# Layer 0 in split products from the fifth group on, earlier row loads, and one reduce at the end of a tile

## The diff under test

Seven things are done. (1) From group index 4 on, six of the seven products of layer 0 are split: ScalarE copies `z` into fp32r `zhi`, VectorE writes the rest `zlo`, and three fp32r matmuls replace one fp32 matmul; the weights are split once. The products are formed one group earlier than before. (2) `z` has one buffer instead of two. (3) The copies into `xbd` of a group stand behind the loads of the next group in the queue; group 0's are made by VectorE. (4) GpSimd makes three sums of 128x512 in a tile in place of four smaller ones, and VectorE one `tensor_reduce` over eleven slots in place of three `tensor_tensor`. (5) `contract_d` and the copy behind it stand one tile later, and `s_sb` has one buffer. (6) Gathers are spread anew. (7) The places in the order are new; the last quarter of `w1` is loaded by ScalarE's queue.

```diff
-Z_AFTER = (6, 7, 8, 9)
+WHOLE = 4
+HALVED = [1, 2, 3]
+Z_AFTER = [(8, 9, 10, 11), (6, 7, 8, 9), (0, 1, 2, 4)]
+Z_AHEAD_AFTER = [None, None, (14, 10, 12, 13), (14, 6, 10, 12)]
+ZHI_AHEAD_AFTER, ZHI_AFTER = [None, None, (None, 18, 21, None), (None, 13, 19, None)], (None, None, None, 1)
+ZLO_AFTER = (None, 0, 2, 4)
-L0_AT = (20, 22, 23, 25, 26, 28, 29)
-L0_AT_0 = (27, 29, 30, 32, 33, 35, 36)
+L0_AT = [(27, 29, 30, 32, 33, 35, 36), (20, 22, 23, 25, 26, 28, 29), (5, 8, 9, 12, 14, 16, 18), (4, 6, 8, 12, 14, 16, 18)]
-L2_AT, Z2_AFTER = 14, 8
-H1_AT, H1_AFTER = 17, 10
-H2_AT, H2_AFTER = 24, 14
-Y_AT, Y_AFTER = 31, 19
+L2_AT, Z2_AFTER = 20, 11
+H1_AT, H1_AFTER = 21, 12
+H2_AT, H2_AFTER = 23, 13
+Y_AT, Y_AFTER = 28, 17
...
+S_AT, S_OUT_AFTER = 6, 4
+SUM1_AFTER = 1
...
             # SyncE's queue, group g
-                    sp.wait_ge(l0_mm, piece(g - 2, len(pieces(g - 2)) - 1))
-                    sp.wait_ge(aux_mm, AUX["R" if g > 2 else "R half", g - 2] + 1)
+                    sp.wait_ge(aux_mm, AUX["R", g - 2, len(pieces(g - 2)) - 1] + 1)
                 sp.wait_ge(x_out, g * COPIES * 16)
                 sp.dma_start(a3[:, u, :], x_first(g, 0, GC)).then_inc(a3_in[u], 16)
-                for c, (lo, hi) in enumerate(PAIRS):
-                    for j in range(lo, hi):
-                        sp.dma_start(z[:, u, j, :], x_dram[g, COPIES * j:COPIES * j + KP, :]).then_inc(b_in[u][c], 16)
-                samples_apart(g)
+                for c in range(len(PAIRS)) if g <= WHOLE else HALVED + [0]:
+                    if g <= WHOLE or c == 0:
+                        sp.wait_ge(l0_mm, piece(g - 1, len(pieces(g - 1)) - 1))
+                    else:
+                        sp.wait_ge(zlo_done, zlo_step(g - 1, c))
+                    for j in range(*PAIRS[c]):
+                        sp.dma_start(z[:, j, :], x_dram[g, COPIES * j:COPIES * j + KP, :]).then_inc(b_in[u][c], 16)
+                if g > 1:
+                    samples_apart(g - 1)
...
             # ScalarE and VectorE
+                nc.scalar.activation(zhi[:, lo - 1:hi - 1, :], z[:, lo:hi, :], ACT.Copy).then_inc(zhi_done, 1)
+                nc.vector.tensor_tensor(zlo[:, lo - 1:hi - 1, :], z[:, lo:hi, :], zhi[:, lo - 1:hi - 1, :].bitcast(F32),
+                                        ALU.subtract).then_inc(zlo_done, 1)
-                nc.vector.tensor_tensor(v[:, 12:16, :], v[:, 12:16, :], v[:, 16:20, :], ALU.add).then_inc(dve_step, 1)
-                nc.vector.tensor_tensor(v[:, 12:12 + n, :], v[:, 12:12 + n, :], v[:, 20:20 + n, :], ALU.add).then_inc(dve_step, 1)
-                nc.vector.tensor_tensor(v[:, 0:4, :], v[:, 0:4, :], v[:, 12:16, :], ALU.add).then_inc(joined, 1)
+                # lo = 12 (8 in the last tile)
+                nc.vector.tensor_reduce(cur1[:, t % 2, :], v[:, lo:NSLOT, :].rearrange("p s m -> p m s"), AX.X,
+                                        ALU.add).then_inc(cur1_done, 1)
             # GpSimd
-                nc.gpsimd.tensor_tensor(v[:, 0:2, :], v[:, 0:2, :], v[:, 2:4, :], ALU.add).then_inc(pool_step, 1)
-                nc.gpsimd.tensor_tensor(cur1[:, t % 2, :], v[:, 0, :], v[:, 1, :], ALU.add).then_inc(cur1_done, 1)
+                nc.gpsimd.tensor_tensor(v[:, 12:16, :], v[:, 8:12, :], v[:, 12:16, :], ALU.add).then_inc(pool_step, 1)
             # TensorE, contract0
+                if g < WHOLE or c == 0:
+                    nc.tensor.matmul(cur0_ps[:, :], w0_sb[:, w], z[:, j, :], start=(j == 0), stop=(j == NJ - 1))
+                else:
+                    nc.tensor.matmul(cur0_ps[:, :], w0hi[:, w], zhi[:, i, :], start=False, stop=False)
+                    nc.tensor.matmul(cur0_ps[:, :], w0lo[:, w], zhi[:, i, :], start=False, stop=False)
+                    ins = nc.tensor.matmul(cur0_ps[:, :], w0hi[:, w], zlo[:, i, :], start=False, stop=(j == NJ - 1))
             # TensorE's loop
-                if t:
-                    contract_d(t - 1)
+                    if t >= 2 and q == S_AT:
+                        contract_d(t - 2)
```

More of the change, by code:

```diff
@@ L30 @@
 SLOTS = (GB + COPIES - 1) // COPIES
-HB = GB // 2
-HC = GC // 2
-HSLOTS = (HB + COPIES - 1) // COPIES
+FIRST = [(0, GT // 2), (GT // 2, GT)]
+FSLOTS = [((hi - lo) * TB + COPIES - 1) // COPIES for lo, hi in FIRST]
 NJ = (F1 // 2 + 1) // COPIES
@@ L42 @@
 NR = 6
+NPROD = 2
 NSLOT = sum(min(FQ, NF - FQ * q) for q in ACT_Q)
@@ L74, in pieces, with phase, before, z_step @@
 def pieces(g):
-    return [(0, GT // 2), (GT // 2, GT)] if g == 0 else [(0, GT)]
+    return FIRST if g == 0 else [(0, GT)]
+def phase(g, places):
+    return places[min(g, len(places) - 1)]
 def gathers(t):
[L81 to L86, removed]
+    def before(t):
+        first = (0, 4, 8, 11, 14, 18, 22, 26, 30, 34, 37, 41, 44)
+        return first[t] if t < len(first) else first[-1] + ((t - len(first) + 1) * SLOTS + GT - 1) // GT
+    return [(2 + i // SLOTS, i % SLOTS) for i in range(before(t), before(t + 1)) if 2 + i // SLOTS < NG]
+def z_step(g, c):
+    order = list(range(len(PAIRS))) if g < WHOLE else HALVED + [0]
+    return (g - 1 + len(FIRST)) * len(PAIRS) + order.index(c) + 1
+def zlo_step(g, c):
+    return (g - WHOLE) * len(HALVED) + HALVED.index(c) + 1
 def nth(g):
@@ L94, in slots @@
 def slots(g):
-    first = 2 * HSLOTS + (g - 1) * SLOTS if g else 0
-    return range(first, first + (SLOTS if g else 2 * HSLOTS))
+    first = sum(FSLOTS) + (g - 1) * SLOTS if g else 0
+    return range(first, first + (SLOTS if g else sum(FSLOTS)))
 def piece(g, i):
@@ L105, in aux_order @@
 def aux_order():
-    order = [("R", 0), ("R half", 0)]
+    order = [("R", 0, 0)]
     for t in range(NT):
@@ L111, in aux_order, with build @@
         for at in range(n * NQ, (n + 1) * NQ):
+            if g == 0:
+                order += [("R", 0, i) for i in range(1, len(FIRST)) if at == FIRST_R_AT[i]]
             if at == (R_AT if g else R_AT_0) and g + 1 < NG:
-                order.append(("R", g + 1))
+                order.append(("R", g + 1, 0))
             if turn is not None:
                 order += [(x, turn) for x, a in (("L2", L2_AT), ("H1", H1_AT), ("H2", H2_AT), ("Y", Y_AT)) if a == at]
-        if t:
-            order.append(("S", t - 1))
-    return {x: i for i, x in enumerate(order + [("S", NT - 1)])}
+            if t >= 2 and at % NQ == S_AT:
+                order.append(("S", t - 2))
+    return {x: i for i, x in enumerate(order + [("S", NT - 2), ("S", NT - 1)])}
 AUX = aux_order()
-def build(nc, ids0, ids, table, eye, w0a, w0b, w1, w2, dense_t, wt1, bt1, wt2, bt2, wt3, out):
+def build(nc, ids0, ids, table, eye, apart, w0a, w0b, w1, w2, dense_t, wt1, bt1, wt2, bt2, wt3, out):
     with ExitStack() as ctx:
@@ L150, in build @@
         w0_sb = sb("w0_sb", [KP, NJ * H])
+        z2t = sb("z2t", [P, P])
+        h1t = sb("h1t", [P, HID1 // P, P])
+        h2t = sb("h2t", [P, HID2 // P, P])
         ident = sb("ident", [KP, KP])
-        idx_raw = sb("idx_raw", [KP, 2, slots(NG - 1).stop], I32)
+        own = sb("own", [P, TB])
+        z0t = sb("z0t", [P, B])
+        idx_raw = z0t[0:KP, 0:2 * slots(NG - 1).stop].rearrange("p (a c) -> p a c", a=2).bitcast(I32)
         idx = sb("idx", [KP, slots(NG - 1).stop], I32)
-        eg = sb("eg", [KP, 2, 2 * HSLOTS * D])
+        eg = sb("eg", [KP, 2, slots(0).stop * D])
         a3 = sb("a3", [KP, 2, GC])
-        z = sb("z", [KP, 2, NJ, GC])
+        z = sb("z", [KP, NJ, GC])
+        zhi = sb("zhi", [KP, NJ - 1, GC], F32R)
+        zlo = sb("zlo", [KP, NJ - 1, GC], F32R)
+        w0hi = sb("w0hi", [KP, (NJ - 1) * H], F32R)
+        w0lo = sb("w0lo", [KP, (NJ - 1) * H], F32R)
         chi = sb("chi", [P, 2, GC], F32R)
@@ L184, in build @@
         padded = sem("padded")
[L185 to L188, removed]
+        first_gathered = [sem(f"first_gathered{i}") for i in range(len(FIRST))]
+        first_out = [sem(f"first_out{i}") for i in range(len(FIRST))]
+        first_a3_in = [sem(f"first_a3_in{i}") for i in range(len(FIRST))]
+        first_b_in = [[sem(f"first_b_in{i}_{c}") for c in range(len(PAIRS))] for i in range(len(FIRST))]
+        first_apart = sem("first_apart")
         gathered = [sem(f"gathered{i}") for i in range(2)]
@@ L196, in build @@
         z_done = sem("z_done")
+        w0hi_done = sem("w0hi_done")
+        w0lo_done = sem("w0lo_done")
+        zhi_done = sem("zhi_done")
+        zlo_done = sem("zlo_done")
         l0_mm = sem("l0_mm")
@@ L251, in samples_apart @@
                 u = g % 2
-                sp.wait_ge(aux_out, AUX["R" if g else "R half", g] + 1)
+                sp.wait_ge(aux_out, AUX["R", g, 0] + 1)
                 if g >= 2:
@@ L263, in _ @@
             sp.dma_start(ident[:, :], eye).then_inc(const_in, 16)
[L264 to L278, removed]
+            sp.dma_start(own[:, :], apart).then_inc(const_in, 16)
+            sp.dma_start(idx_raw[:, :, slots(0).stop:], ids).then_inc(rest_in, 16)
+            for i, (lo, hi) in enumerate(FIRST):
+                cols, m = slice(lo * P, hi * P), FSLOTS[i]
```

(187 more changed lines are left out.)

152 lines of the change are left out of this document (70 added, 82 removed).

## The computation

```python
x0 = xk = e                                    # (512, 39, 16)
for W in (f0, f1, f2):
    z = jnp.einsum('bfd,bgd->bfgd', x0, xk).reshape(b, f * g, d)
    cur = jnp.einsum('bpd,pm->bmd', z, W)      # (512, 128, 16)
    outs.append(cur); xk = cur
z = jnp.sum(jnp.concatenate(outs, axis=1), axis=-1)
h = relu(concat([z, dense_ctx]) @ W_top1 + b_top1); h = relu(h @ W_top2 + b_top2); y = h @ W_top3
```

## Baseline

| | us |
|---|---|
| median of the runs | 673.06 |
| profiled execution | 673.57 |
| its span | 671.8 |
| busy over the span: TensorE, VectorE, ScalarE, GpSimd | 652.2, 512.8, 460.8, 461.5 |
| of the 42 us from 436 to 478: TensorE, VectorE, ScalarE, GpSimd | 42.00, 36.20, 32.88, 34.29 |
| of the 60 us from 40 to 100: TensorE | 58.23 |
| copy of 128x1280 into `w1hi` on ScalarE, one | 1.272 |

### One profiled run, no edit

The page is one execution under the profiler, slowest core; times in us unless marked ns, Lnnn a source line. Parts: engine busy times, 40 slices in busy tenths (PEclk is TensorE's granted clock), DMA queues, the critical chain, the costliest instruction groups (busy, mean ns, idle before and its releaser), DMA issues.

```text
span 671.8 us, 10383 instructions
## 1 busy us (share of the span) xinstructions
PE 652.2 (97%) x2906; PEld 499.1 (74%) x2906; DVE 512.8 (76%) x1330; ACT 460.8 (69%) x1604; POOL 461.5 (69%) x437
## 2 busy tenths in 40 slices
PE   4899999999999999999999999999999999999998
PEld 3576768677797777768688686867779777777877
DVE  4389888889836788888883689888984678888880
ACT  3275869687745777869583595968774577786971
POOL 6788797978754587878783469797865468644540
PEclk9899999999999999999999999999999999999999
DMA  7528824050310321414140040504032032130000
GB/s 188 138 66 236 228 45 138 9 137 11 102 45 3 100 48 48 99 23 124 20 127 7 20 122 8 140 8 137 12 96 52 2 99 49 48 98 0 1 0 1
DMA packets 45967, 47.64 MB, mean 71 GB/s; under 512 B 17686, under 2 KB 30213, under 8 KB 45782
## 3 DMA queue, kind: packets, MB, share of 16 engines
q1 hardware_dynamic: 39279, 43.15, 23.1%
q0 software_dynamic: 5664, 1.38, 2.6%
q10 hardware_dynamic: 967, 2.46, 1.3%
HBM read 40.40 MB, written 5.24 MB: 68 GB/s over the span
## 4 chain that ended last, share of the span: by engine, by line
PE 93%; DMA 3%; SPq 1%; ACT 1%; POOL 1%; DVE 1%; issue 1%; ACTq 0%
PE ring L625 21%; PE ring L626 21%; PE ring L627 21%; PE cur_ps L664 14%; PE aux L683 5%; PE aux L677 5%; PE aux L695 2%; PE aux L643 1%; PE aux L700 1%; DMA eg<-tables,idx 1%; POOL eg L327 1%; PE cur_ps L652 1%; SPq L257 1%; DMA x_by_field<-eg 1%; DMA z<-x_by_field 1%
## 5 line engine op out<-in xcount | busy, mean ns | idle before, releaser
L373 ACT ACTIVATE prod<-ring,xr 128x128 f32<-128x128 f32 x1472 | 413.7, 375 | 128.5 <-PE ring L627 119.1
L522 DVE SCALAR_TENSOR_TENSOR prod<-ring,xr,prod 128x128 f32<-128x128 f32 x1024 | 285.9, 343 | 108.6 <-PE ring L627 87.8
L625 PE MATMUL ring<-w1hi,chi 128*128 128x512 f32 (+1 forms) x640 | 304.5, 476 | 0.9 <-DVE clo L508 0.9
L626 PE MATMUL ring<-w1lo,chi 128*128 128x512 f32 (+1 forms) x640 | 249.6, 390 | 0.0
L627 PE MATMUL ring<-w1hi,clo 128*128 128x512 f32 (+1 forms) x640 | 249.6, 390 | 0.0
L327 POOL DMA_INDIRECT eg<-tables,idx x177 | 191.5, 1082 | 48.9 <-issue 48.1
L625 PEld LDWEIGHTS ring<-w1hi,chi 128*128 128x128 f32 x640 | 120.5, 188 | 49.6 <-issue 22.1
L626 PEld LDWEIGHTS ring<-w1lo,chi 128*128 128x128 f32 x640 | 121.0, 189 | 47.6 <-issue 21.6
L627 PEld LDWEIGHTS ring<-w1hi,clo 128*128 128x128 f32 x640 | 120.3, 188 | 25.9
L336 POOL TENSOR_TENSOR prod<-prod 128x512 f32<-128x512 f32 x64 | 94.5, 1477 | 51.6 <-DVE prod L522 51.5
L339 POOL TENSOR_TENSOR prod<-prod 128x512 f32<-128x512 f32 x64 | 88.2, 1379 | 43.0 <-DVE prod L522 39.2
(11 more groups left out here) (65 smaller groups left out, 238.1 us busy)
## 6 DMA issues: line engine op xcount, KB each, us to landing
z<-x_by_field SPq DMA_DIRECT2D x105, 240.0 KB, 5.2
a<-x_by_field SPq DMA_DIRECT2D x15, 240.0 KB
x_by_field<-eg SPq DMA_DIRECT2D x30, 110.0 KB
eg<-tables,idx POOLq DMA_INDIRECT x177, 2.6
w_sb<-w SPq DMA_DIRECT2D x1, 2496.0 KB, 9.9
xbd<-xr SPq DMA_DIRECT2D x128, 10.0 KB
s_sb<-w ACTq DMA_DIRECT2D x3, 640.0 KB, 10.5
x_by_field<-eg SPq DMA_DIRECT2D x15, 100.0 KB
```

The source lines that it names most:

```text
L373: ins = nc.scalar.activation(prod[:, t % 2, FQ * k + i, :], bank(t, q)[:, i * H:(i + 1) * H], ACT.Copy, scale=xr[:, g % 2, n, f:f + 1])
L522: ins = nc.vector.scalar_tensor_tensor(out=v, in0=bank(t, q)[:, i * H:(i + 1) * H], scalar=xr[:, g % 2, n, f:f + 1], in1=v, op0=ALU.mult, ...
L625: nc.tensor.matmul(o, chi[:, g % 2, c], w1hi[:, w], start=True, stop=False)
L626: nc.tensor.matmul(o, chi[:, g % 2, c], w1lo[:, w], start=False, stop=False)
```

## Expected

The prediction took TensorE to bound the kernel: 673.1 us, less 11.5 for the split, plus 1.5 for waits on VectorE, plus 1.5 in the first groups, less 0.5 in the tail, gives 664 us, range 657 to 673.

## On the chip

Change in run time: +8.0%.

The changed kernel takes 727.39 us, median of four runs (724.81 to 727.53); the kernel before, beside it, 673.41 us. The ratio is 1.0802, 95% interval 1.0776 to 1.0827: slower by 54 us.

The account below looks back on a forecast made before the run.

Parts of the forecast that it names:

- The step that failed: VectorE's reduce of 1408 elements at a tile's end: 1.6 to 1.9 us, replacing three sums of 1.99 us.
- The lower estimate: VectorE's reduce of 1408 elements at 1.6 us, by the rate of the subtraction of 1280 elements in 1.492 us.
- VectorE would stay below TensorE: VectorE would have 33.1 to 34.2 us of a shortened group of 35 us: nearly full, but below TensorE.
- the ring: Six banks between TensorE and VectorE, claimed to absorb the lumps in VectorE's work.
- GpSimd's work would stay about equal: GpSimd, busy 34.29 of 42 us before, would have about as much work after the change.
- The sum: Whole forecast by terms: 673.1 - 11.5 + 1.5 + 1.5 - 0.5 = 664 us.
- The sum of the split, 72 x 0.16 = 11.5 us: TensorE, layer 0: 0.70 for 0.86 us saves 0.16 us in each of 6 products of 12 groups.
- the 1.2 us forecast: VectorE's rest of 120x1024 at 1.2 us, three a group: +3.6 us a group.
- The 1.5 us charged for waits on VectorE: A loss of 1.5 us over the whole kernel for waits on VectorE.
- The strongest way to a slower end: Strided reduce at 2.5 us or more; VectorE, over 36 us a group, sets the pace in 12 groups; slower: chance 0.11.
- The price of 680 us: Kernel time about 680 us if the slow reduce loses the split's saving and early loads come late on top.
- The premise: TensorE bounds the kernel where the change acts, busy all 42 us from 436 to 478; VectorE has 36.20.

## Looking back

### Why the prediction was wrong

It forecast 664 us, a gain of 9 us; the kernel takes 727.4 us, a loss of 54 us.

**The step that failed: the reduce was sized at 1.6 to 1.9 us, and it takes 2.67 us.** Those figures came from VectorE instructions that read in order of address. This reduce takes eleven slots that lie 128 fp32 elements, 512 bytes, apart. With the reading order alone changed, so that the same 1408 elements are read in order of address (and wrong slots added), the reduce took 1.61 us and the kernel 678.5 us (one run; 681.9 us, median of four, with the gathers moved as well). That is the main cause of the measured outcome: 48.9 of the 54 us. The lower estimate was right for a reduce that reads in order. The Trainium skill has the rule: "SBUF — State Buffer", section "Door 1: The DMA port swizzle", says that SBUF is read by lines of 16 bytes and that each access crossing to a new line pays, so that four fp32 can be had from a line. The trace agrees in kind: with every element on another line the reduce takes 2.67 us for 1.61 us, 1.66 times as long.

**That VectorE would stay below TensorE, and the ring would absorb the lumps, failed with it.** A microsecond more on each of 64 tiles sat not only in VectorE's load but in a circle of engines: reduce, fused step, GpSimd's second sum, two gathers, GpSimd's third sum, next reduce, 10.3 us on the average of three tiles where a tile had 9. That GpSimd's work would stay about equal failed as well, and lengthened the circle: its second sum took a median 2.12 us, for 1.28 us before. The sum compared busy times and followed no circle. With the two gathers moved behind the third sum, VectorE's idle time ahead of the reduce fell from 46.9 to 0.6 us and the kernel to 700.2 us; there VectorE, 120.97 of 125 us busy, set the pace. So circle and load stood close together, and the slow reduce was in both.

**The sum of the split, 72 x 0.16 = 11.5 us, was right as work and wrong as time.** A split product takes 0.69 us for 0.86 us, as forecast, and a rest 1.244 us for the 1.2 us forecast. But with the reduce in order and the gathers moved, the kernel took 681.9 us with the split and 674.0 us without it. TensorE's saving went into waits on VectorE for free banks (3.8 us of idle time in 120, 0.9 without the split), and about 9 us were lost before the first layer 2, near 6 of them in the third and fourth groups. The 1.5 us charged for waits on VectorE were mis-sized; in the changed kernel TensorE idles 41.1 us for VectorE. Which of the split's pieces costs the 9 us stays open.

**The strongest way to a slower end named the right instruction and about its time:** a strided reduce of 2.5 us or more, with VectorE setting the pace. The path was another: VectorE was not full in the changed kernel (36.98 of 42 us), it waited for GpSimd inside the circle. The price of 680 us took VectorE's load and late row loads and left that wait out, and a slower end was given a chance of 0.11.

**A smaller part of the loss is TensorE's clock, for which the sum had no term.** In the profiled execution of the changed kernel the granted clock falls to the lower of its two levels, 1.2 GHz, for 3.4 us at a time, at 90.9, 155.8 and 196.7 us; its mean is 0.993 there and 0.983 in the three other runs, 0.997 in the kernel before and 1.000 with the reduce in order. An estimate from these means is at most 10 of the 54 us (1.7% of 725.6 us less 0.3% of 671.8), and it is less where TensorE was not the engine waited for.

**The premise was right:** TensorE had bound the kernel before, with 42.00 of 42 us. That bound held only as long as VectorE, at 36.20 of 42, was given no more.

Single additions in place of the reduce were no way back: with four of them in its place the kernel took 757.8 us. Beside GpSimd's sum they stretch, 256 columns from 0.43 to 1.85 us, and the four take 3.2 us on the mean, 2.07 us where no sum runs beside them. And with the reduce in order, the gathers moved and no split, everything else of the change came out at 674.0 us, 0.25% (0.11 to 0.39) above the kernel before: loads, samples, places and sums together cost next to nothing.

### What to carry to other kernels

Price an instruction by a row with the same reading order, not only the same number of elements: a reduce over the outer axis of a tile reads at a stride. Where one engine is full and the next at 86%, walk the circle of waits between engines for one tile and add its links, with the queue's other work, such as gathers, in it; busy shares do not show it. A saving on the full engine is worth its size only while the engines that feed and drain it have room at the moments when it needs them.

### What the runs showed of the hardware

- A reduce of 128x1408 fp32 on VectorE took 1.61 us in order of address and 2.67 us at a stride of 512 bytes.
- Additions of two SBUF operands on VectorE stretched beside GpSimd's sums: 256 columns took a median 0.43 us alone and 1.85 us beside one. GpSimd's sums stretched too: in the changed kernel the second sum took 1.26 to 1.30 us with no two-operand addition or product of VectorE beside it and a median 2.14 us beside a product or rest of 1024 columns. The reduce did not stretch beside a sum, in either order (1.60 to 1.62 us in order, 2.53 to 2.73 us strided).
